# Moving a few prologue and loop instructions of a one-core linear-attention block, with a second buffer for q's exponentials

## The chip, the cores and the metric

The kernel runs on one core of one Trainium2 chip. The metric is the device time of one execution in microseconds (us). The engines are named as in the profile: PE is the matrix engine (PEld its weight loads), DVE the vector engine, ACT the scalar engine, POOL the GpSimd engine, and SP the engine that issues most DMA transfers. Each works through its own list of instructions in order, and they meet only at semaphores.

## What is computed

`x` is 8 batches of 256 tokens of 256 features, in float32, with 16 heads of 16 features. `cond` gives each batch a row of 256, used as the embedding and as the gate. Masks play no part.

```python
xn = layer_norm(x, norm_g, norm_b)
q = softmax((xn @ Wq + bq).reshape(B, T, H, dh), axis=-1)   # over the 16 features of a head
k = softmax((xn @ Wk + bk).reshape(B, T, H, dh), axis=1)    # over the 256 tokens
v = (xn @ Wv + bv).reshape(B, T, H, dh)
ctx = einsum('bnhd,bnhl->bhdl', k, v)
y = einsum('bnhd,bhdl->bnhl', q, ctx).reshape(B, T, D)
scale, shift = split(silu(emb) @ emb_W + emb_b, 2)
h = layer_norm(y, sn_g, sn_b) * (1 + scale) + shift
out = x + gate * (silu(h) @ out_W + out_b)
```

## The kernel before, in words

One batch is one step of a software pipeline, and the order of each engine's list is written out by hand. The batch is two tiles of 128 tokens (T = 2) and two blocks of 128 features (C = 2). Weights and the operands beside them are split into a high part in the rounded matmul type and a low part that holds the rest, so a projection is three passes: hi by hi, hi by lo, lo by hi.

The path of batch b through the engines:

- **x side.** DVE takes the batch statistics (`stats_x`, L495 and L498). ACT adds eps and negates the mean (`moments_x`, L765 and L766). POOL raises to the power -1/2 (`power_x`, L911 and L914) and writes the normalised rows into `xhat` (`normalise_x`, L921). There is one `xhat` buffer, so `normalise_x(b)` waits until PE has transposed batch b-1. PE transposes it (`transpose_x`, L230), ACT and DVE split it into `xt_hi` (L736) and `xt_lo` (L507).
- **k, q, v.** PE projects k (L281 to L284), DVE takes its maximum (L524), ACT the exponential (`exp_k`, L749), PE transposes it and ACT copies it to `ek_tok` (`copy_ek`, L787). q is projected to tokens, DVE subtracts each head's maximum (`q_max` L534, `q_shift` L541), PE transposes it into the bank `ps_x` (`transpose_q`, L343), and ACT takes the exponential into `eq` (`exp_q`, L793). v is copied to `v_tok` (L781).
- **context and y.** PE builds the context (L361), DVE scales it by the reciprocal sums into the block diagonal `ctx_bd` (`mask_context`, L553; `mask_rec`, L760 on ACT, makes the mask), PE multiplies it with `eq` (`attend`, L374), DVE divides into `y` (`scale_y`, L560 and L564) and takes its statistics. ACT makes its moments (`moments_y`, L772 and L774), POOL the normalised `yhat` (`power_y` L937 and L940, `normalise_y` L948).
- **output.** PE transposes `yhat` (`transpose_y`, L387), ACT and DVE apply the affine map and silu, PE multiplies by out_W (`project_out`), DVE gates, and POOL adds. `residual(r)` on POOL (L957 and L959) folds gate times out_b into `x_all`; `add_residual` (L966) adds the rest and releases the store.

Step b of the loop (b = 1 to 6) runs on PE as `project_k(b)`, `transpose_q(b-1)`, `project_v(b)` (or `project_out(b-5)`), `transpose_x(b+1)`, `transpose_y(b-2)` from b = 2 on, `attend(b-1)`, `project_v(b)` where it was not done, `transpose_ek(b)`, `project_q(b)`, `context(b)`. A prologue does batch 0 and prepares the weights; after the loop batch 7 is finished in halves.

Four places of this order matter here. `stats_x(2)` stands on DVE after `k_reciprocal(0)` and `stats_x(3)` after `k_max(1)`. `moments_x(2)` stands on ACT after `mask_rec(0)` and `moments_x(3)` in step 1. The high part of out_W (`wo_hi`, L877) is made by ACT at the end of step 1, and the low part (`wo_lo`, L1010) by POOL in step 1 ahead of `power_y(0)`. And `eq` is one buffer, so an exponential of q waits until the attend of the batch before has read it:

```python
def exp_q(b):
    act.wait_ge(qt_mm, b + 1)
    if b >= 1:
        act.wait_ge(y_mm, b)
```

After the loop ACT's list reads `copy_v(7)`, `exp_q(7)`, `copy_ek(7)`, `mask_rec(7)`; PE's reads `transpose_q(7)`, `transpose_ek(7)`, `attend(6)`, `context(7)`, `transpose_y(5)`, `attend(7)`.

Of the kernel before, what the change touches and what calls it, by code (L numbers as in the profile page):

```python
# [19 lines left out]
def linear_attention_block(nc, x, cond, wq, wk, wv, emb_w, out_w, out_b, vectors, bqv, out):  # L20
# [6 lines left out]
    B, N, D = x.shape  # L27
    T, C = N // P, D // P
    DH = D // HEADS
    HC = P // DH  # L30
    W = DH + 1
# [5 lines left out]
    with ctx:  # L37
        def sb(name, shape, dt=F32):
            return ctx.enter_context(nc.sbuf_tensor(name, shape, dt))
# [56 lines left out]
        ek_tok = sb("ek_tok", [P, T, D])  # L96
        qmax = sb("qmax", [P, T, HEADS])
        q_sh = sb("q_sh", [P, T, D])
        eq = sb("eq", [P, C, N])
        v_tok = sb("v_tok", [P, T, D])  # L100
        ctx_bd = sb("ctx_bd", [P, C, HC, W])
        qrec = sb("qrec", [P, T, HEADS])
# [109 lines left out]
        def _(pe):  # L212
            mm = nc.tensor.matmul
# [151 lines left out]
            def attend(b):  # L365
                pe.wait_ge(eq_done, b + 1)
                pe.wait_ge(ctx_bd_done, b + 1)
                if b == 0:
                    pe.wait_ge(den_done, 2)
                if b == L:  # L370
                    pe.wait_ge(y_done, L)
                for t in range(T):
                    for h in range(C):
                        ins = mm(ps_y[:, t, h * HC * W:(h + 1) * HC * W], eq[:, h, t * P:(t + 1) * P],  # L374
                                 ctx_bd[:, h, :, :], start=True, stop=True)
                    if t == T - 1 or b == L:
                        ins.then_inc(y_mm, 1)
# [113 lines left out]
        def _(dve):  # L491
            def stats_x(b):
                dve.wait_ge(x_in[x_part[b]], 16)
                for t in range(T):
                    dve.bn_stats(st1[:, b, t, :], x_all[:, b, t, :]).then_inc(st1_done, 1)  # L495
                dve.wait_ge(st1_done, 2 * (b + 1))
                for t in range(T):
                    dve.bn_aggr(mv1[:, b, t, :], st1[:, b, t, :]).then_inc(mv1_done, 1)  # L498
                if b < 1:
                    dve.wait_ge(mv1_done, 2 * (b + 1))  # L500
                    dve.tensor_scalar(ve1[:, b, :], mv1[:, b, :, 1], EPS, None, ALU.add).then_inc(ve0_done, 1)

# [14 lines left out]
            def weight_lo(n):  # L517
                dve.wait_ge(w_hi_done[n], 1)
                dve.tensor_tensor(w_lo[n][:, :, :], w_f[n][:, :, :], w_hi[n][:, :, :].bitcast(F32),
                                  ALU.subtract).then_inc(w_lo_done[n], 1)  # L520
# [137 lines left out]
            weight_lo("v")  # L658
            k_max(0)
            weight_lo("q")  # L660
            split_x(1)
            q_max(0)
            q_shift(0)
            k_reciprocal(0)
            stats_x(2)
            dve.wait_ge(emb_mm, 1)
            dve.scalar_tensor_tensor(out=emb_o[:, :, :],
                                     in0=ps_s[:, 0, 0:2 * C * B].rearrange("p (j b) -> p j b", b=B), scalar=0.5,
# [6 lines left out]
            for b in range(1, B):  # L675
                k_max(b)
                if b == 1:
                    dve.wait_ge(emb_h_done, 1)
                    dve.tensor_tensor(h_scale[:, :, :].rearrange("p b c -> p c b"), scale_h[:, :, :],
                                      sng_v.unsqueeze(2).to_broadcast([P, C, B]), ALU.mult).then_inc(affine_done, 1)  # L680
                    dve.tensor_tensor(shift_h[:, :, :], scale_h[:, :, :],
                                      snb_v.unsqueeze(2).to_broadcast([P, C, B]), ALU.mult).then_inc(emb_h_done, 1)
                    stats_x(3)
                    dve.wait_ge(emb_h_done, 2)
                    dve.scalar_tensor_tensor(out=h_bias[:, :, :].rearrange("p b c -> p c b"),
                                             in0=emb_o[:, C:2 * C, :], scalar=0.5, in1=shift_h[:, :, :],
                                             op0=ALU.mult, op1=ALU.add).then_inc(affine_done, 1)
                if b >= 3:
                    split_s(b - 3)
                if b + 3 < B:  # L690
                    stats_x(b + 3)
                if b == L:
                    break
                if b >= LAG:
                    gate_o(b - LAG)
                split_x(b + 1)
                scale_y(b - 1)
                stats_y(b - 1)
                k_reciprocal(b)
                variance_y(b - 1)  # L700
                q_max(b)
                q_shift(b)
                mask_context(b)
                if b >= 2:
                    silu(b - 2)
# [25 lines left out]
        def _(act):  # L731
# [20 lines left out]
            def mask_rec(b):  # L752

                act.wait_ge(krec_done, b + 1)
                if b == 0:
                    act.wait_ge(mask_done, 3)
                else:
                    act.wait_ge(ctx_bd_done, b)
                for h in range(C):
                    nc.scalar.activation(rec_mask[:, h, :], head_mask[:, :, 0], ACT.Identity,  # L760
                                         scale=krec[:, h:h + 1]).then_inc(rec_mask_done, 1)
# [21 lines left out]
            def copy_ek(b):  # L783
                act.wait_ge(ekt_mm, b + 1)
                if b >= 1:
                    act.wait_ge(ctx_mm, b)
                nc.scalar.activation(ek_tok[:, :, :], ps_t[:, :, :], ACT.Identity).then_inc(ek_tok_done, 1)  # L787

            def exp_q(b):
                act.wait_ge(qt_mm, b + 1)  # L790
                if b >= 1:
                    act.wait_ge(y_mm, b)
                nc.scalar.activation(eq[:, :, :], ps_x[:, :, :], ACT.Exp).then_inc(eq_done, 1)  # L793

            def tanh_h(b):
                act.wait_ge(yt_mm, b + 1)
# [54 lines left out]
            copy_v(0)  # L851
            hi_x(1)
            copy_ek(0)
            mask_rec(0)
            moments_x(2)

            for b in range(1, L):
                if b >= 3:
                    hi_s(b - 3)
                exp_q(b - 1)  # L860
                exp_k(b)
                if b == 1:
                    moments_x(3)
                hi_x(b + 1)
                if b + 3 < B:
                    moments_x(b + 3)
                if b >= 2:
                    tanh_h(b - 2)
                copy_v(b)
                copy_ek(b)  # L870
                mask_rec(b)
                moments_y(b - 1)
                if b >= 2:
                    half_h(b - 2)
                else:
                    act.wait_ge(w_in["o"], 16)
                    nc.scalar.activation(w_hi["o"][:, :, :], w_raw["o"][:, :, :],  # L877
                                         ACT.Identity).then_inc(w_hi_done["o"], 1)
                if b == 2:
                    act.wait_ge(affine_done, 2)  # L880
                    nc.scalar.activation(h_full[:, :, :], h_scale[:, L - 2:B, :], ACT.Identity,
                                         scale=2.0).then_inc(full_done, 1)
                    nc.scalar.activation(h_full_bias[:, :, :], h_bias[:, L - 2:B, :], ACT.Identity,
                                         scale=2.0).then_inc(full_done, 1)
# [20 lines left out]
        def _(pool):  # L905
# [61 lines left out]
                                        ALU.add).then_inc(res_done, 1)  # L967


            res_at = {2: (0,), 3: (1,), 4: (2,), 5: (3, 4), 6: (5, 6)}  # L970

            nc.gpsimd.memset(ones[:, :], 1.0).then_inc(ones_done, 1)
            nc.gpsimd.memset(minus_half[:, :], -0.5).then_inc(half_done, 1)
# [23 lines left out]
            normalise_x(1)  # L997
            power_x(2)
            normalise_x(2)

            for b in range(1, L):
                if b == 1:
                    power_x(3)
                if b + 2 < B:
                    normalise_x(b + 2)
                if b + 3 < B:
                    power_x(b + 3)
                if b == 1:
                    pool.wait_ge(w_hi_done["o"], 1)
                    nc.gpsimd.tensor_tensor(w_lo["o"][:, :, :], w_raw["o"][:, :, :], w_hi["o"][:, :, :].bitcast(F32),  # L1010
                                            ALU.subtract).then_inc(w_lo_done["o"], 1)
                    pool.wait_ge(gate_in, 32)
                for r in res_at.get(b, ()):
                    residual(r)
                power_y(b - 1)
                normalise_y(b - 1)
                if b >= LAG:
                    add_residual(b - LAG)
# [32 lines left out]
```

## Time and profile before

| what | value |
|---|---|
| median of 3 runs | 96.29 us (96.25 to 96.58) |
| the profiled execution | 96.37 us |
| its span, first to last instruction | 94.6 us |
| PE busy, share of the span | 86.5 us, 91% |
| DVE busy | 69.6 us, 74% |
| POOL busy | 59.4 us, 63% |
| ACT busy | 55.1 us, 58% |
| chain of work that ended last: PE / POOL / issue | 56% / 21% / 14% |
| granted PE clock | 9 tenths or more in all 40 slices |

The busy times are sums over the span, so they do not tell at which place an engine is waited for. The timeline rows give for each instruction its start, its duration, and in brackets the idle time of its engine just before it, with the instruction whose end is taken to have ended that idle time. A row of windows gives a stretch, its length, the busy time of PE, PEld, DVE, ACT and POOL in it with the number of instructions, the granted PE clock as a share of full speed, the busy share of the DMA engines, and GB/s. Durations of matmuls are modelled, and those of POOL are rough.

### The profile page before, as it was taken

How to read it: one execution, taken by the hardware profiler on the slowest of the kernel's cores; microseconds unless marked ns; L12 is line 12 of the kernel's file. 1: busy time of each engine (PE TensorE's matmuls, PEld its weight loads, DVE VectorE, ACT ScalarE, POOL GpSimd, SP SyncE). 2: the span in 40 equal slices, each digit the busy share in tenths (PEclk: the TensorE clock that was granted, in tenths of full speed). 3: DMA queues.
4: the chain of work that ended last, by engine and by line, in shares of the span. 5: the costliest groups of instructions: out<-in, count | busy, mean ns of one | idle time of the engine just before them, and what ended most of it. 6: DMA issues, size and time to landing. Idle time of an engine off the chain costs nothing.

```text
span 94.6 us, 2070 instructions
## 1 busy us (share of the span) xinstructions
PE 86.5 (91%) x690; PEld 83.4 (88%) x690; DVE 69.6 (74%) x178; ACT 55.1 (58%) x153; POOL 59.4 (63%) x103
## 2 busy tenths in 40 slices
PE   5999999995999799999999999999999958999930
PEld 5977799994999699999999999999999847999920
DVE  0537891798797289889979978596868644999870
ACT  2405347256856667996797694758466439429300
POOL 6440083028909997399479759999969500688980
PEclk9999999999999999999999999999999999999999
DMA  2999996000000000000000000002000200000566
GB/s 43 297 325 337 387 419 249 0 7 0 0 3 0 7 3 0 0 3 0 0 7 0 0 0 0 7 0 111 0 0 0 111 0 7 7 0 0 222 233 210
DMA packets 4188, 7.09 MB, mean 75 GB/s; under 512 B 465, under 2 KB 1873, under 8 KB 4050
## 3 DMA queue, kind: packets, MB, share of 16 engines
q1 hardware_dynamic: 3744, 6.69, 19.9%
q10 hardware_dynamic: 434, 0.28, 1.0%
q8 instruction: 5, 0.08, 0.3%
q14 instruction: 5, 0.04, 0.2%
HBM read 4.87 MB, written 2.10 MB: 74 GB/s over the span
## 4 chain that ended last, share of the span: by engine, by line
PE 56%; POOL 21%; issue 14%; DVE 2%; POOLq 1%; ACT 1%; ACTq 0%
POOL x_all L966 6%; PE ps_y L374 5%; PE ps_y L361 4%; PE ps_v L291 4%; PE ps_x L230 4%; PE ps_v L295 4%; PE ps_k L217 4%; PE ps_v L293 4%; POOL yhat L948 3%; PE ps_s L387 3%; PE ps_q L295 3%; PE ps_q L291 2%; PE ps_q L293 2%; POOL xhat L921 2%; PE ps_t L331 2%
## 5 line engine op out<-in xcount | busy, mean ns | idle before, releaser
L911 POOL TENSOR_TENSOR rstd<-ve,minus_half 128x2 f32<-128x2 f32 x8 | 5.6, 697 | 12.3 <-ACT nm L766 12.0
L921 POOL TENSOR_SCALAR xhat<-x_all,rstd,nmr 128x256 f32<-128x256 f32 x14 | 8.1, 586 | 5.2 <-PE ps_x L230 4.8
L959 POOL TENSOR_TENSOR x_all<-x_all,gob 128x512 f32<-128x512 f32 x8 | 10.2, 1281 | 0.6
L507 DVE SCALAR_TENSOR_TENSOR xt_lo<-ps_x,xt_hi 128x512 fp32r<-128x512 f32 x8 | 5.5, 692 | 6.3 <-ACT xt_hi L736 6.3
L966 POOL TENSOR_TENSOR x_all<-o_g,x_all 128x512 f32<-128x512 f32 x7 | 8.8, 1289 | 0.5 <-DVE o_g L594 0.5
L374 PE MATMUL ps_y<-ctx_bd,eq 128*128 128x136 f32 x64 | 8.8, 281 | 0.1
L495 DVE BATCH_NORM_STATS2 st<-x_all 128x6 f32<-128x256 f32 x16 | 6.0, 414 | 3.4 <-DMA x_all<-in_x 3.4
L374 PEld LDWEIGHTS ps_y<-ctx_bd,eq 128*128 128x128 f32 x64 | 8.0, 191 | 0.3 <-issue 0.3
L948 POOL TENSOR_SCALAR yhat<-y,rstd,nmr 128x256 f32<-128x256 f32 x14 | 7.7, 556 | 0.7
L281 PE MATMUL ps_k<-xt_hi,wk_hi 128*128 128x256 f32 x28 | 7.9, 305 | 0.0
L749 ACT ACTIVATE ek<-ps_k,nkmax 128x256 f32<-128x256 f32 x16 | 7.4, 477 | 0.7 <-DVE nkmax L524 0.7
L534 DVE TENSOR_REDUCE qmax<-ps_q 128x32 f32<-128x512 f32 x8 | 5.4, 675 | 3.2 <-PE ps_q L295 3.2
L361 PE MATMUL ps_y<-v_tok,ek_tok 128*128 128x128 f32 x56 | 7.4, 275 | 0.0
L781 ACT ACTIVATE v_tok<-ps_v 128x512 f32<-128x512 f32 x8 | 4.8, 596 | 4.3 <-PE ps_v L295 4.3
L282 PE MATMUL ps_k<-xt_hi,wk_lo 128*128 128x256 f32 x28 | 7.3, 280 | 0.0
L760 ACT ACTIVATE rec_mask<-head_mask,krec 128x8 f32<-128x8 f32 x16 | 4.0, 302 | 5.5 <-DVE krec L530 5.5
L291 PE MATMUL ps_q<-wq_hi,xt_hi 128*128 128x256 f32 x32 | 7.0, 301 | 0.0
L291 PE MATMUL ps_v<-wv_hi,xt_hi 128*128 128x256 f32 x32 | 7.0, 298 | 0.0
L361 PEld LDWEIGHTS ps_y<-v_tok,ek_tok 128*128 128x128 f32 x56 | 6.8, 191 | 0.0
L295 PE MATMUL ps_v<-wv_lo,xt_hi 128*128 128x256 f32 x32 | 6.4, 281 | 0.0
L295 PE MATMUL ps_q<-wq_lo,xt_hi 128*128 128x256 f32 x32 | 6.4, 281 | 0.0
L293 PE MATMUL ps_v<-wv_hi,xt_lo 128*128 128x256 f32 x32 | 6.4, 281 | 0.0
(166 smaller groups left out, 278.9 us busy)
## 6 DMA issues: line engine op xcount, KB each, us to landing
out<-x_all SPq DMA_DIRECT2D x7, 256.0 KB, 2.0
x_all<-in_x SPq DMA_DIRECT2D x1, 1024.0 KB, 8.7
gate_bc<-in_cond SPq DMA_DIRECT2D x1, 1024.0 KB, 9.8
x_all<-in_x SPq DMA_DIRECT2D x2, 256.0 KB, 3.8
emb_sb<-in_emb_W SPq DMA_DIRECT2D x1, 512.0 KB, 5.8
x_all<-in_x SPq DMA_DIRECT2D x1, 512.0 KB, 6.2
wk_raw<-in_Wk SPq DMA_DIRECT2D x1, 256.0 KB, 3.0
wv_raw<-in_Wv SPq DMA_DIRECT2D x1, 256.0 KB, 4.7
```

The source lines that it names most:

```text
L281: mm(ps_k[:, h, :], w_hi["k"][:, c, cols], xt_hi[:, par, c, :], start=(c == 0), stop=False)
L282: mm(ps_k[:, h, :], w_lo["k"][:, c, cols], xt_hi[:, par, c, :], start=False, stop=False)
L291: mm(dst, hi(c), w_hi[n][:, c, :], start=(c == 0), stop=False)
L293: mm(dst, lo(c), w_hi[n][:, c, :], start=False, stop=False)
L295: ins = mm(dst, hi(c), w_lo[n][:, c, :], start=False, stop=(c == C - 1))
L361: ins = mm(dst[:, h, :], ek_tok[:, t, cols], v_tok[:, t, cols], start=(t == 0), stop=(t == T - 1))
L374: ins = mm(ps_y[:, t, h * HC * W:(h + 1) * HC * W], eq[:, h, t * P:(t + 1) * P], ctx_bd[:, h, :, :], start=True, stop=True)
L749: nc.scalar.activation(ek[:, h, :], ps_k[:, h, :], ACT.Exp, bias=nkmax[:, h:h + 1], accum_out=ksum[:, h:h + 1]).then_inc(ek_done, 1)
L921: ins = nc.gpsimd.tensor_scalar(xhat[:, t, :], x_all[:, b, t, :], rstd1[:, b, t:t + 1], nmr1[:, b, t:t + 1], ALU.mult, ALU.add)
L948: nc.gpsimd.tensor_scalar(yhat[:, t, :], y[:, b % 2, t, :], rstd2[:, b % 2, t:t + 1], nmr2[:, b % 2, t:t + 1], ALU.mult, ALU.add).then_inc ...
L959: nc.gpsimd.tensor_tensor(x_all[:, b, :, :], x_all[:, b, :, :], gob[:, :].unsqueeze(1).to_broadcast([P, T, D]), ALU.add).then_inc(xres_don ...
L966: nc.gpsimd.tensor_tensor(x_all[:, b, :, :], o_g[:, b % 4, :, :], x_all[:, b, :, :], ALU.add).then_inc(res_done, 1)
```

## The change

`eq` gets two buffers, used by the parity of the batch, and `exp_q(b)` waits for the attend of batch b-2 instead of b-1. `stats_x(2)` and `stats_x(3)` go on DVE between `weight_lo("q")` and `split_x(1)`. On ACT `moments_x(2)`, `moments_x(3)` and `wo_hi` go ahead of `mask_rec(0)`. On POOL `power_x(3)` and `wo_lo` stand at the end of the prologue. The table `res_at` gives residuals 0 to 4 to steps 1 to 5, one each; steps 6 and the end are as they were.

```diff
@@ -96,7 +96,7 @@
         ek_tok = sb("ek_tok", [P, T, D])
         qmax = sb("qmax", [P, T, HEADS])
         q_sh = sb("q_sh", [P, T, D])
-        eq = sb("eq", [P, C, N])
+        eq = sb("eq", [P, 2, C, N])
         v_tok = sb("v_tok", [P, T, D])
         ctx_bd = sb("ctx_bd", [P, C, HC, W])
         qrec = sb("qrec", [P, T, HEADS])
@@ -371,7 +371,7 @@
                     pe.wait_ge(y_done, L)
                 for t in range(T):
                     for h in range(C):
-                        ins = mm(ps_y[:, t, h * HC * W:(h + 1) * HC * W], eq[:, h, t * P:(t + 1) * P],
+                        ins = mm(ps_y[:, t, h * HC * W:(h + 1) * HC * W], eq[:, b % 2, h, t * P:(t + 1) * P],
                                  ctx_bd[:, h, :, :], start=True, stop=True)
                     if t == T - 1 or b == L:
                         ins.then_inc(y_mm, 1)
@@ -658,11 +658,12 @@
             weight_lo("v")
             k_max(0)
             weight_lo("q")
+            stats_x(2)
+            stats_x(3)
             split_x(1)
             q_max(0)
             q_shift(0)
             k_reciprocal(0)
-            stats_x(2)
             dve.wait_ge(emb_mm, 1)
             dve.scalar_tensor_tensor(out=emb_o[:, :, :],
                                      in0=ps_s[:, 0, 0:2 * C * B].rearrange("p (j b) -> p j b", b=B), scalar=0.5,
@@ -680,7 +681,6 @@
                                       sng_v.unsqueeze(2).to_broadcast([P, C, B]), ALU.mult).then_inc(affine_done, 1)
                     dve.tensor_tensor(shift_h[:, :, :], scale_h[:, :, :],
                                       snb_v.unsqueeze(2).to_broadcast([P, C, B]), ALU.mult).then_inc(emb_h_done, 1)
-                    stats_x(3)
                     dve.wait_ge(emb_h_done, 2)
                     dve.scalar_tensor_tensor(out=h_bias[:, :, :].rearrange("p b c -> p c b"),
                                              in0=emb_o[:, C:2 * C, :], scalar=0.5, in1=shift_h[:, :, :],
@@ -788,9 +788,9 @@
 
             def exp_q(b):
                 act.wait_ge(qt_mm, b + 1)
-                if b >= 1:
-                    act.wait_ge(y_mm, b)
-                nc.scalar.activation(eq[:, :, :], ps_x[:, :, :], ACT.Exp).then_inc(eq_done, 1)
+                if b >= 2:
+                    act.wait_ge(y_mm, b - 1)
+                nc.scalar.activation(eq[:, b % 2, :, :], ps_x[:, :, :], ACT.Exp).then_inc(eq_done, 1)
 
             def tanh_h(b):
                 act.wait_ge(yt_mm, b + 1)
@@ -851,16 +851,17 @@
             copy_v(0)
             hi_x(1)
             copy_ek(0)
+            moments_x(2)
+            moments_x(3)
+            act.wait_ge(w_in["o"], 16)
+            nc.scalar.activation(w_hi["o"][:, :, :], w_raw["o"][:, :, :], ACT.Identity).then_inc(w_hi_done["o"], 1)
             mask_rec(0)
-            moments_x(2)
 
             for b in range(1, L):
                 if b >= 3:
                     hi_s(b - 3)
                 exp_q(b - 1)
                 exp_k(b)
-                if b == 1:
-                    moments_x(3)
                 hi_x(b + 1)
                 if b + 3 < B:
                     moments_x(b + 3)
@@ -872,10 +873,6 @@
                 moments_y(b - 1)
                 if b >= 2:
                     half_h(b - 2)
-                else:
-                    act.wait_ge(w_in["o"], 16)
-                    nc.scalar.activation(w_hi["o"][:, :, :], w_raw["o"][:, :, :],
-                                         ACT.Identity).then_inc(w_hi_done["o"], 1)
                 if b == 2:
                     act.wait_ge(affine_done, 2)
                     nc.scalar.activation(h_full[:, :, :], h_scale[:, L - 2:B, :], ACT.Identity,
@@ -967,7 +964,7 @@
                                         ALU.add).then_inc(res_done, 1)
 
 
-            res_at = {2: (0,), 3: (1,), 4: (2,), 5: (3, 4), 6: (5, 6)}
+            res_at = {1: (0,), 2: (1,), 3: (2,), 4: (3,), 5: (4,), 6: (5, 6)}
 
             nc.gpsimd.memset(ones[:, :], 1.0).then_inc(ones_done, 1)
             nc.gpsimd.memset(minus_half[:, :], -0.5).then_inc(half_done, 1)
@@ -997,18 +994,17 @@
             normalise_x(1)
             power_x(2)
             normalise_x(2)
+            power_x(3)
+            pool.wait_ge(w_hi_done["o"], 1)
+            nc.gpsimd.tensor_tensor(w_lo["o"][:, :, :], w_raw["o"][:, :, :], w_hi["o"][:, :, :].bitcast(F32),
+                                    ALU.subtract).then_inc(w_lo_done["o"], 1)
 
             for b in range(1, L):
-                if b == 1:
-                    power_x(3)
                 if b + 2 < B:
                     normalise_x(b + 2)
                 if b + 3 < B:
                     power_x(b + 3)
                 if b == 1:
-                    pool.wait_ge(w_hi_done["o"], 1)
-                    nc.gpsimd.tensor_tensor(w_lo["o"][:, :, :], w_raw["o"][:, :, :], w_hi["o"][:, :, :].bitcast(F32),
-                                            ALU.subtract).then_inc(w_lo_done["o"], 1)
                     pool.wait_ge(gate_in, 32)
                 for r in res_at.get(b, ()):
                     residual(r)
```

How the lists stand, first DVE at the end of the prologue, as a difference (`+` is the change). `st1` and `mv1` are the statistics of x, `xt_lo` is `split_x(1)`, `krec` is `k_reciprocal(0)`, and the line numbers of the change are those of its own file:

```order
 L524 TENSOR_REDUCE nkmax<-ps_k 128x2
 L519 TENSOR_TENSOR wq_lo<-wq_f,wq_hi 128x512
+L495 BN_STATS st1<-x_all 128x6 x2
+L498 BN_AGGR mv1<-st1 128x2 x2
+L495 BN_STATS st1<-x_all 128x6 x2
+L498 BN_AGGR mv1<-st1 128x2 x2
 L507 SCALAR_TENSOR_TENSOR xt_lo<-ps_x,xt_hi 128x512
 L534 TENSOR_REDUCE qmax<-ps_q 128x32
 L541 TENSOR_TENSOR q_sh<-ps_q,qmax 128x512
 L530 RECIPROCAL krec<-ksum 128x2
-L495 BN_STATS st1<-x_all 128x6 x2
-L498 BN_AGGR mv1<-st1 128x2 x2
```

Both pairs of statistics now stand ahead of the split of batch 1; the second one came from behind `k_max(1)`, further down the list.

ACT at the same place; `ek_tok` is `copy_ek(0)`, `rec_mask` is `mask_rec(0)`, `eq` is `exp_q(0)`, `ek` is `exp_k(1)`:

```order
 L787 ACTIVATE ek_tok<-ps_t 128x512
-L760 ACTIVATE rec_mask<-head_mask,krec 128x8 x2
 L765 ACTIVATE ve1<-mv1,eps_c 128x2
 L766 ACTIVATE nm1<-mv1 128x2
+L765 ACTIVATE ve1<-mv1,eps_c 128x2
+L766 ACTIVATE nm1<-mv1 128x2
+L857 ACTIVATE wo_hi<-wo_raw 128x512
+L760 ACTIVATE rec_mask<-head_mask,krec 128x8 x2
 L793 ACTIVATE eq<-ps_x 128x512
 L749 ACTIVATE ek,ksum<-ps_k,nkmax 128x256 x2
-L765 ACTIVATE ve1<-mv1,eps_c 128x2
-L766 ACTIVATE nm1<-mv1 128x2
```

Five instructions now run ahead of `mask_rec(0)`, and none of them is left between `exp_k(1)` and the split of batch 2.

POOL from `normalise_x(2)` (the first `xhat`) to `normalise_y(0)` (`yhat`). Before:

```order
L921 TENSOR_SCALAR xhat<-x_all,rstd1,nmr1 128x256 x2
L911 TENSOR_TENSOR rstd1<-ve1,minus_half 128x2
L914 TENSOR_TENSOR nmr1<-nm1,rstd1 128x2
L921 TENSOR_SCALAR xhat<-x_all,rstd1,nmr1 128x256 x2
L911 TENSOR_TENSOR rstd1<-ve1,minus_half 128x2
L914 TENSOR_TENSOR nmr1<-nm1,rstd1 128x2
L1010 TENSOR_TENSOR wo_lo<-wo_raw,wo_hi 128x512
L937 TENSOR_TENSOR rstd2<-ve2,minus_half 128x2
L940 TENSOR_TENSOR nmr2<-nm2,rstd2 128x2
L948 TENSOR_SCALAR yhat<-y,rstd2,nmr2 128x256 x2
```

In the change:

```order
L918 TENSOR_SCALAR xhat<-x_all,rstd1,nmr1 128x256 x2
L908 TENSOR_TENSOR rstd1<-ve1,minus_half 128x2
L911 TENSOR_TENSOR nmr1<-nm1,rstd1 128x2
L999 TENSOR_TENSOR wo_lo<-wo_raw,wo_hi 128x512
L918 TENSOR_SCALAR xhat<-x_all,rstd1,nmr1 128x256 x2
L908 TENSOR_TENSOR rstd1<-ve1,minus_half 128x2
L911 TENSOR_TENSOR nmr1<-nm1,rstd1 128x2
L954 TENSOR_TENSOR gob<-gate_bc,outb_bc 128x256
L956 TENSOR_TENSOR x_all<-x_all,gob 128x512
L934 TENSOR_TENSOR rstd2<-ve2,minus_half 128x2
L937 TENSOR_TENSOR nmr2<-nm2,rstd2 128x2
L945 TENSOR_SCALAR yhat<-y,rstd2,nmr2 128x256 x2
```

`wo_lo` moved from between batch 4's power and `power_y(0)` to a place ahead of `normalise_x(3)`, and the two instructions of `residual(0)` now stand ahead of `power_y(0)`.

## Rows read from the trace of the kernel before

**Rows 1.** windows of steps 1, 2 and 4: span, then busy us (instructions) of each engine.
```profile
18.40:27.02 8.62, 7.60 (x67) 7.40 (x66) 7.55 (x31) 4.97 (x17) 4.82 (x10) 1.00 0.01 2
27.02:35.77 8.75, 8.07 (x72) 7.83 (x70) 6.29 (x17) 6.00 (x20) 7.12 (x11) 1.00 0.01 4
...
43.58:51.43 7.85, 7.85 (x71) 7.85 (x70) 7.19 (x19) 6.43 (x21) 5.91 (x11) 1.00 0.01 2
```

**Rows 2.** timeline of PE, those steps: start us, us, instruction [idle before <-releaser].
```profile
22.95 0.66 PE L230 MATMUL ps_x<-ident,xhat 128*128 128x128 f32 x4 [1.02 <-POOL xhat L921]
...
31.68 0.66 PE L387 MATMUL ps_s<-ident,yhat 128*128 128x128 f32 x4 [0.68 <-POOL yhat L948]
...
46.95 0.60 PE L230 MATMUL ps_x<-ident,xhat 128*128 128x128 f32 x4
```

**Rows 3.** timelines of ACT (first three rows) and POOL, prologue to step 1.
```profile
16.47 0.61 ACT L787 ACTIVATE ek_tok<-ps_t 128x512 f32<-128x512 f32 x1
19.31 0.50 ACT L760 ACTIVATE rec_mask<-head_mask,krec 128x8 f32<-128x8 f32 x2 [2.23 <-DVE krec L530]
...
27.43 0.19 ACT L774 ACTIVATE nm<-mv 128x2 f32<-128x2 f32 x1
...
20.71 0.69 POOL L911 TENSOR_TENSOR rstd<-ve,minus_half 128x2 f32<-128x2 f32 x1 [5.73 <-ACT nm L766]
...
21.78 1.11 POOL L921 TENSOR_SCALAR xhat<-x_all,rstd,nmr 128x256 f32<-128x256 f32 x2
...
28.22 1.29 POOL L1010 TENSOR_TENSOR wo_lo<-wo_raw,wo_hi 128x512 fp32r<-128x512 f32 x1 [2.22 <-ACT wo_hi L877]
...
30.53 1.09 POOL L948 TENSOR_SCALAR yhat<-y,rstd,nmr 128x256 f32<-128x256 f32 x2
```

**Rows 4.** timeline of DVE, end of the prologue.
```profile
16.62 0.69 DVE L507 SCALAR_TENSOR_TENSOR xt_lo<-ps_x,xt_hi 128x512 fp32r<-128x512 f32 x1 [2.07 <-ACT xt_hi L736]
```

**Rows 5.** windows of one residual (POOL), one stats_x (DVE), one moments_x (ACT).
```profile
41.87:43.96 2.09, 2.09 (x21) 2.09 (x20) 2.02 (x8) 1.51 (x7) 2.01 (x3) 1.00 0.00 0
21.37:22.32 0.95, 0.55 (x5) 0.35 (x3) 0.92 (x6) 0.95 (x4) 0.77 (x4) 1.00 0.00 0
20.24:20.56 0.32, 0.32 (x5) 0.32 (x4) 0.32 (x3) 0.32 (x3) 0.00 (x0) 1.00 0.00 0
```

**Rows 6.** page: DMA slices; DMA issue to landing, us; SP timeline of that issue.
```profile
DMA  2999996000000000000000000002000200000566
...
x_all<-in_x SPq DMA_DIRECT2D x1, 512.0 KB, 6.2
...
4.21 0.37 SPq L188 DMA_DIRECT2D x_all<-in_x  x1
```

**Rows 7.** timelines of PE, ACT, DVE and POOL where the loop's last context is built.
```profile
75.03 0.65 PE L343 MATMUL ps_x<-ident,q_sh 128*128 128x128 f32 x4
77.14 0.60 ACT L793 ACTIVATE eq<-ps_x 128x512 f32<-128x512 f32 x1 [1.59 <-PE ps_y L374]
77.48 0.69 DVE L564 TENSOR_TENSOR y<-ps_y,qrec 128x512 f32<-128x512 f32 x1
77.64 0.59 ACT L787 ACTIVATE ek_tok<-ps_t 128x512 f32<-128x512 f32 x1
78.33 1.13 PE L361 MATMUL ps_k<-v_tok,ek_tok 128*128 128x128 f32 x8 [1.28 <-issue]
79.50 0.42 DVE L553 TENSOR_TENSOR ctx_bd<-ps_k,rec_mask 128x256 f32<-128x256 f32 x1 [1.33 <-PE ps_k L361]
...
80.95 0.24 POOL L930 TENSOR_SCALAR ve<-mv 128x2 f32<-128x2 f32 x1 [6.11 <-DVE mv L578]
```

**Rows 8.** timelines of POOL and DVE where both read SBUF at once.
```profile
13.47 1.51 POOL L921 TENSOR_SCALAR xhat<-x_all,rstd,nmr 128x256 f32<-128x256 f32 x2
...
13.82 0.73 DVE L519 TENSOR_TENSOR wq_lo<-wq_f,wq_hi 128x512 fp32r<-128x512 f32 x1
...
22.32 0.14 DVE L685 SCALAR_TENSOR_TENSOR h_bias<-emb_o,shift_h 128x16 f32<-128x16 f32 x1
```

## The prediction, made before the change was run

> **What bounds the kernel now.** I read the windows of the loop's steps first, a step running from one `project_k` to the next. In step 4 PE is busy for all of its 7.85 us, while DVE (7.19), ACT (6.43) and POOL (5.91) have room [rows 1]: from there on PE sets the pace, and nothing that other engines do less of can show. Steps 1 and 2 are different. Step 1 takes 8.62 us with 7.60 busy, though it has one transpose fewer than step 4 (`transpose_y` starts in step 2), and step 2 takes 8.75 with 8.07 busy [rows 1]. PE's timeline names the two holes: `transpose_x(2)` starts at 22.95 after 1.02 us of waiting for POOL's `xhat`, and `transpose_y(0)` at 31.68 after 0.68 us of waiting for POOL's `yhat` [rows 2].
>
> Next, why POOL was late. It stood idle for 5.73 us until 20.71, waiting for ACT's moments of batch 2 [rows 3]. ACT made them only after `mask_rec(0)`, which itself waited 2.23 us, to 19.31, for `krec` [rows 3], and DVE took the statistics only after that `krec`. The data did not hold this up: the list orders did. The second hole is of the same kind. POOL waited 2.22 us for `wo_hi` and spent 1.29 on `wo_lo` ahead of `yhat` [rows 3], though ACT's moments of y were done at 27.62 [rows 3], before `wo_lo` began at 28.22.
>
> Last, the end of the loop. `context(7)` starts at 78.33 after 1.28 us that the profile puts down to "issue" [rows 7]. Just ahead of it ends `copy_ek(7)` (77.64 + 0.59 = 78.23), one of its inputs, and `copy_ek(7)` stood behind `exp_q(7)`, which waited 1.59 us for `attend(6)` because `eq` was one buffer [rows 7]. All that follows hangs on this: `mask_context(7)` waits 1.33 for the context, the last whole batch's variance comes behind it on DVE, and POOL waits 6.11 us for that, to 80.95 [rows 7].
>
> **The change, part by part.** *Statistics 2 and 3 in the prologue.* DVE had a hole of 2.07 us just ahead of `split_x(1)` at 16.62 [rows 4]. A `stats_x` takes 0.95 [rows 5], so two take 1.90 and fit, with 0.17 to spare. The batches' transfer is issued at 4.21 and takes 6.2 [rows 6], so it is in at about 10.4, four us before the hole opens at 14.55. Cost: nothing. Without that cover it would be up to 1.90, all on `split_x(1)`.
>
> *Moments 2 and 3 and `wo_hi` on ACT.* `copy_ek(0)` ends at 17.08 and `mask_rec(0)` could not start before 19.31 [rows 3]. Into these 2.23 us go two moments of 0.32 [rows 5] and `wo_hi`, which I take at the 0.61 of `copy_ek`, a copy of as many elements [rows 3]: 1.25 in all, so ACT is free again at about 18.3. The wait for out_W is over by then: the DMA engines are idle from the eighth slice on, that is from 7 x 94.6 / 40 = 16.6 [rows 6], before `wo_hi` begins at about 17.7. Cost: nothing while that holds; without it, whatever out_W comes later than 18.7.
>
> *POOL in the prologue.* With the moments of batch 2 there at about 17.5, the power and `xhat(2)` (21.78 - 20.71 = 1.07, then 1.11 [rows 3]) are done at about 19.7. In step 4 `transpose_x` starts 46.95 - 43.58 = 3.37 after the step [rows 1, 2], so in step 1 PE comes to it at 18.40 + 3.37 = 21.77. It finds `xhat` ready and starts 22.95 - 21.77 = **1.18 earlier**. The bounds are the 1.02 of the recorded wait and 1.24, which adds the 0.06 that four transposes take longer after a wait (0.66 for 0.60 [rows 2]). POOL goes on with the power of batch 3 (1.07) to 20.8 and `wo_lo` (1.29) to 22.1. PE's transpose that frees `xhat` ends at about 22.4, so `wo_lo` is hidden.
>
> *Residual 0 in step 1.* This is the part that could take something back: it puts 2.09 us of POOL [rows 5] ahead of `power_y(0)`. POOL runs `xhat(3)` from 22.4 to 23.5, the power of batch 4 to 24.6, the residual to 26.7. The moments of y, 1.18 earlier, come at 27.62 - 1.18 = 26.4, so the residual delays `power_y(0)` by some 0.3. `yhat(0)` is then done at 26.7 + 1.07 + 1.11 = 28.9. PE cannot reach `transpose_y(0)` before it has begun `transpose_x(3)`, at (27.02 - 1.18) + 3.37 = 29.2. So the second hole closes too: step 2 takes step 4's 7.85 for its 8.75, **0.90 earlier** (the recorded wait alone is 0.68; nothing if POOL is late). The wait for the gate's broadcast, moved along with it, is over: by the slices every load is in by 16.6 [rows 6]. In steps 3 to 5 POOL has one residual instead of one or two, and PE is the bound there: nothing either way.
>
> *Two buffers for q's exponentials.* In the loop the old wait was for an attend of the step before, long past: nothing. At the end `exp_q(7)` now waits for `transpose_q(7)`, which ends at 75.03 + 0.65 = 75.68, and starts at about 75.72. `copy_ek(7)` follows 0.50 later as before (77.14 to 77.64), at 76.2 or with `transpose_ek(7)`, by 76.3; it ends by 76.8 to 76.9, and `context(7)` starts 0.1 later, when `attend(6)` leaves PE. It ends 1.13 later, at about 78.0. What is late next: DVE's `y` runs from 77.48 to 78.17 [rows 7] in front of `mask_context(7)`. So that one starts at about 78.1 instead of 79.50, and everything behind it, the statistics, POOL's last `yhat` and the five adds at the end, comes **1.40 earlier**. The bounds are 0, if another wait has its end there, and the 1.45 by which `context(7)` itself moves.
>
> *The sum.* 1.18 + 0.90 + 1.40 = 3.48. The profiled execution took 96.37, 1.77 beyond its span, and gives 96.37 - 3.48 = 92.89. The median of the runs shown is 0.08 lower, so in their terms **92.8 us**.
>
> *A row and a rule on POOL beside DVE.* While DVE subtracted two SBUF operands of 512 columns (from 13.82), POOL's `xhat` took 1.51 [rows 8] instead of 1.11 [rows 3]; DVE's `h_bias`, two SBUF operands of 16 columns, took only 0.14 in the middle of POOL's `xhat(2)` [rows 8], so a small one was not held. In the change `wo_lo` runs from 20.8 to 22.1, where DVE has three such small ones ahead of the next `stats_x`; by the row they cost nothing. The Trainium skill, page "SBUF — State Buffer", section "Who interferes with whom", states that a DVE instruction with two SBUF inputs and a GpSimd instruction that reads SBUF exclude each other for the whole instruction, the second one waiting. By that rule DVE would be held until 22.1, its next `stats_x` (0.95) would end at about 23.2 against a `split_x(2)` due at 23.0, and the sum would be up to 0.2 smaller, 93.0; the first row agrees with the rule, the `h_bias` row does not.
>
> **The rivals.** *POOL is late for `yhat(0)`.* If step 1's new queue on POOL runs slower than its rows, as `xhat(1)` did by 0.40 [rows 8], the margin of 29.2 - 28.9 = 0.3, and the 0.60 for which `transpose_x(3)` runs [rows 2], go, and hole two stays, in the worst case whole: 92.8 + 0.90 = **93.7**. For it: the thin margin. Against it: no DVE instruction with two large SBUF operands stands in that stretch.
>
> *The end of the loop gains nothing.* "Issue" is no named wait [rows 7]; if something else holds `context(7)`, or the chain behind it is held again, 92.8 + 1.40 = **94.2**. Against it: the 0.1 between the end of `copy_ek(7)` and PE's start fits a hand-over. This is also the case in which that part of the change does not do what it says.
>
> *Slower.* The moved statistics put DVE's wait for batches 2 and 3 ahead of `split_x(1)`, `q_max(0)` and all of step 1. If that transfer came in later than 14.7, each us more would delay the whole kernel by one. It eats the 3.48 at a landing of 18.2 and makes the kernel 0.5% slower at 18.7: there **96.8**. Against it: 10.4 by its own row [rows 6], and nothing of the loads is reordered.
>
> **How the numbers follow.** The forecast has 0.74, POOL late 0.11, the end unmoved 0.08, slower 0.02, and 0.05 goes to smaller losses of up to 0.9 spread over several of these covers. The forecast's own range is 92.4 to 93.2: 0.4 below for the upper bounds of the terms (1.24 and 1.45, together 0.11 more) and the spread of the runs shown, 0.33; 0.4 above for the recorded waits as lower bounds (0.16 and 0.22 less). Alone it holds less than 8 in 10, so the range reaches to POOL late, **92.4 to 93.8**; the end unmoved stays out. About 0.5% is what a measurement of this kernel can tell from no change. All cases but the slower one are more than 2% faster, so faster has 0.96, the same 0.02, slower 0.02.
>
> **What would show it.** Right: PE's waits ahead of `transpose_x(2)` and `transpose_y(0)` gone and steps 1 and 2 at about 7.4 and 7.85; `split_x(1)` still at 16.6; `context(7)` straight behind `attend(6)`, and `mask_context(7)` behind `y` with no idle time; the last five adds starting about 3.5 earlier than before. Wrong: a wait of PE for `yhat` in step 2 (POOL late), a hole of over 1 us ahead of `context(7)` (the second buffer hides nothing), DVE waiting for a DMA ahead of its statistics, or a new wait inside steps 3 to 6.

## The result, and the profile after

| | before | after |
|---|---|---|
| median of 4 runs | 96.27 us (96.20 to 96.58) | 92.56 us (92.47 to 92.86) |
| the profiled execution, its span | 96.37, 94.6 | 92.86, 91.1 |
| start of step 1, 2, 3 | 18.40, 27.02, 35.77 | 18.41, 25.83, 33.66 |
| start of step 6 | 69.98 | 67.89 |
| POOL's last variance (`power_y(6)`) | 80.95 | 77.44 |

The ratio is 0.9614, with a 95% interval of 0.9583 to 0.9645: 3.7 us less. A second set of runs, beside the experiments below, gave 92.66 us and 0.9626 (0.9606 to 0.9646). One remark for the section on experiments: in the one with out_W's parts put back, half of the executions had a lower mean granted PE clock (0.97 to 0.98, for 0.99 to 1.00), the profiled one among them, and its ratio is taken from the others.

The windows of the changed kernel for steps 1, 2 and 4, against [rows 1] (length, then busy time of PE, PEld, DVE, ACT, POOL, the granted clock, DMA share, GB/s):

```profile
18.41:25.83 7.42, 7.42 (x67) 7.42 (x66) 6.70 (x23) 4.18 (x13) 6.30 (x12) 1.00 0.00 0
25.83:33.66 7.83, 7.83 (x72) 7.83 (x70) 6.25 (x17) 5.33 (x19) 6.29 (x11) 1.00 0.01 4
41.49:49.34 7.85, 7.85 (x72) 7.85 (x70) 7.19 (x19) 6.43 (x21) 6.22 (x11) 1.00 0.01 2
```

PE is now busy for the whole of each. Step 1 fell from 8.62 to 7.42 us, step 2 from 8.75 to 7.83, and step 4 has the same 7.85.

PE's timeline, against [rows 2, 7]:

```profile
21.79 0.60 PE L230 MATMUL ps_x<-ident,xhat 128*128 128x128 f32 x4
22.22 1.09 PE L374 MATMUL ps_y<-ctx_bd,eq 128*128 128x136 f32 x8
...
29.64 0.60 PE L387 MATMUL ps_s<-ident,yhat 128*128 128x128 f32 x4
...
67.89 0.37 PE L281 MATMUL ps_k<-xt_hi,wk_hi 128*128 128x256 f32 x1
...
74.81 1.13 PE L361 MATMUL ps_k<-v_tok,ek_tok 128*128 128x128 f32 x8
```

There is no bracket, so no wait, on `transpose_x(2)`, on `transpose_y(0)`, or on the loop's last context. The row at 67.89 is the start of step 6.

ACT's timeline, in the prologue, at the high part of batch 2's split (`xt_hi`), and where `exp_q(7)` and `copy_ek(7)` stand, against [rows 3, 7]:

```profile
17.53 0.63 ACT L857 ACTIVATE wo_hi<-wo_raw 128x512 fp32r<-128x512 f32 x1
19.33 0.50 ACT L760 ACTIVATE rec_mask<-head_mask,krec 128x8 f32<-128x8 f32 x2 [1.17 <-DVE krec L530]
...
22.42 0.60 ACT L736 ACTIVATE xt_hi<-ps_x 128x512 fp32r<-128x512 f32 x1 [0.34 <-PE ps_x L230]
...
73.62 0.60 ACT L793 ACTIVATE eq<-ps_x 128x512 f32<-128x512 f32 x1 [0.16 <-PE ps_x L343]
74.12 0.59 ACT L787 ACTIVATE ek_tok<-ps_t 128x512 f32<-128x512 f32 x1
```

`wo_hi` lies wholly in front of `mask_rec(0)`, which still waits 1.17 us for `krec` and starts at 19.33, where it started before (19.31). `exp_q(7)` no longer waits for an attend, only 0.16 us for its own transpose.

POOL's timeline from `xhat(2)` to `yhat(0)`, and at the end, against [rows 3, 7]:

```profile
18.52 1.09 POOL L918 TENSOR_SCALAR xhat<-x_all,rstd,nmr 128x256 f32<-128x256 f32 x2
...
20.50 1.29 POOL L999 TENSOR_TENSOR wo_lo<-wo_raw,wo_hi 128x512 fp32r<-128x512 f32 x1
22.57 1.09 POOL L918 TENSOR_SCALAR xhat<-x_all,rstd,nmr 128x256 f32<-128x256 f32 x2 [0.78 <-PE ps_x L230]
...
27.68 1.09 POOL L945 TENSOR_SCALAR yhat<-y,rstd,nmr 128x256 f32<-128x256 f32 x2
...
77.44 0.24 POOL L927 TENSOR_SCALAR ve<-mv 128x2 f32<-128x2 f32 x1 [4.69 <-DVE mv L578]
...
82.07 6.25 POOL L963 TENSOR_TENSOR x_all<-o_g,x_all 128x512 f32<-128x512 f32 x5 [0.49 <-DVE o_g L594]
```

`xhat(2)` starts 3.26 us earlier than before, `wo_lo` fits ahead of `xhat(3)`, and `yhat(0)` is done at 27.68 + 1.09 = 28.77, 0.87 before PE asks for it. Each end of the chain has moved along, down to the five adds, 3.52 us earlier than before. In the kernel before, PE began step 6 and POOL the five adds here:

```profile
69.98 0.37 PE L281 MATMUL ps_k<-xt_hi,wk_hi 128*128 128x256 f32 x1
...
85.59 6.25 POOL L966 TENSOR_TENSOR x_all<-o_g,x_all 128x512 f32<-128x512 f32 x5 [0.50 <-DVE o_g L594]
```

DVE's timeline, with the embedding's three small instructions (L680, L682, L685), and where the last context is scaled:

```profile
16.64 0.69 DVE L507 SCALAR_TENSOR_TENSOR xt_lo<-ps_x,xt_hi 128x512 fp32r<-128x512 f32 x1 [0.22 <-ACT xt_hi L736]
...
20.95 0.87 DVE L680 TENSOR_TENSOR h_scale<-scale_h,vec 128x16 f32<-128x16 f32 x1
21.74 0.16 DVE L682 TENSOR_TENSOR shift_h<-scale_h,vec 128x16 f32<-128x16 f32 x1
21.94 0.18 DVE L685 SCALAR_TENSOR_TENSOR h_bias<-emb_o,shift_h 128x16 f32<-128x16 f32 x1
22.03 0.74 DVE L495 BATCH_NORM_STATS2 st<-x_all 128x6 f32<-128x256 f32 x2
...
23.05 0.69 DVE L507 SCALAR_TENSOR_TENSOR xt_lo<-ps_x,xt_hi 128x512 fp32r<-128x512 f32 x1
...
75.38 0.69 DVE L564 TENSOR_TENSOR y<-ps_y,qrec 128x512 f32<-128x512 f32 x1
75.99 0.41 DVE L553 TENSOR_TENSOR ctx_bd<-ps_k,rec_mask 128x256 f32<-128x256 f32 x1
```

Three things stand here. `split_x(1)` starts at 16.64 after 0.22 us of waiting, as against 16.62 after 2.07 [rows 4]: the hole is filled almost to the brim. `mask_context(7)` follows `y` with no wait, 0.61 us after its start. And `h_scale`, 16 columns, takes 0.87 us, until 21.82, while POOL's `wo_lo` (20.50 + 1.29) ends at 21.79.

### The profile page after: what moved, and what is told of

It is laid out like the page before. It is cut to its first block, busy times and chain, and to the rows that moved or that the text cites. A ratio compares the mean times of both kernels' runs of the same rounds, so it can differ in the third digit from the quotient of the medians.

```text
span 91.1 us, 2069 instructions
## 1 busy us (share of the span) xinstructions
PE 85.9 (94%) x690; PEld 83.4 (92%) x690; DVE 70.4 (77%) x178; ACT 54.8 (60%) x153; POOL 59.3 (65%) x103
## 4 chain that ended last, share of the span: by engine, by line
PE 71%; POOL 14%; issue 9%; POOLq 1%; ACT 1%; ACTq 0%
PE ps_y L374 6%; PE ps_y L361 6%; POOL x_all L963 6%; PE ps_v L291 5%; PE ps_v L295 5%; PE ps_v L293 5%; PE ps_x L230 4%; PE ps_k L217 4%; PE ps_k L284 3%; PE ps_k L281 3%; PE ps_k L282 3%; PE ps_q L295 3%; PE ps_q L293 3%; PE ps_q L291 3%; PE ps_t L331 3%
## 5 line engine op out<-in xcount | busy, mean ns | idle before, releaser
L908 POOL TENSOR_TENSOR rstd<-ve,minus_half 128x2 f32<-128x2 f32 x8 | 5.6, 695 | 8.8 <-ACT nm L766 8.6
L934 POOL TENSOR_TENSOR rstd<-ve,minus_half 128x2 f32<-128x2 f32 x7 | 4.9, 704 | 3.0 <-ACT nm L774 2.9
```

## The experiments

Each was timed beside the kernel before on the same chip; ratios are against that. The theory was the prediction's: three holes on PE's path, made by list order and by one buffer, each a term of its own, with the rest of the moved work hidden. The first four runs undo or do one part alone, the next three push on POOL in step 1, and the last three are about what POOL and DVE do to each other there.

**One buffer for q's exponentials again**

```diff
-        eq = sb("eq", [P, 2, C, N])
+        eq = sb("eq", [P, C, N])
...
-                if b >= 2:
-                    act.wait_ge(y_mm, b - 1)
+                if b >= 1:
+                    act.wait_ge(y_mm, b)
...
```

> The change with one buffer for q's exponentials again, everything else as in the change. If copy_ek(7) queued behind exp_q(7) is what held context(7): 1.4 us slower than the change, 92.56 + 1.4 = 94.0, with context(7) starting about 1.4 after attend(6) leaves PE. If something else held it (the rival of the end that gains nothing): 92.6.

Measured: 94.08 us, ratio 0.9784 (0.9765 to 0.9802), so 1.4 to 1.6 slower than the change by the medians and ratios of its two sets of runs. Its timelines of ACT and PE:

```profile
74.95 0.60 ACT L793 ACTIVATE eq<-ps_x 128x512 f32<-128x512 f32 x1 [1.59 <-PE ps_y L374]
75.45 0.59 ACT L787 ACTIVATE ek_tok<-ps_t 128x512 f32<-128x512 f32 x1
76.14 1.13 PE L361 MATMUL ps_k<-v_tok,ek_tok 128*128 128x128 f32 x8 [1.28 <-issue]
```

The wait of 1.59 us for the attend is back on `exp_q(7)`, `copy_ek(7)` comes behind it, and PE has the 1.28 of "issue" again. The unnamed wait of [rows 7] was this one.

**Two buffers for q's exponentials alone**, in the kernel before: the same lines the other way round.

> The kernel before with the two buffers for q's exponentials alone. If the end of the loop is a term by itself: 96.27 - 1.4 = 94.85, both holes of steps 1 and 2 unchanged (1.0 and 0.7 us). If it only pays when the two earlier holes are closed: 96.3.

Measured: 94.84 us, 0.9864 (0.9848 to 0.9879). PE's timeline:

```profile
22.86 0.66 PE L230 MATMUL ps_x<-ident,xhat 128*128 128x128 f32 x4 [1.02 <-POOL xhat L921]
...
31.59 0.66 PE L387 MATMUL ps_s<-ident,yhat 128*128 128x128 f32 x4 [0.69 <-POOL yhat L948]
...
76.81 1.13 PE L361 MATMUL ps_k<-v_tok,ek_tok 128*128 128x128 f32 x8
```

Both early holes stand as they were, and the last context starts without a wait, 6.92 us after step 6 began (69.89) instead of 8.35. The term stands by itself.

**Statistics, moments and power of batches 2 and 3 alone**, in the kernel before:

```diff
             weight_lo("q")
+            stats_x(2)
+            stats_x(3)
             split_x(1)
...
             copy_ek(0)
+            moments_x(2)
+            moments_x(3)
             mask_rec(0)
-            moments_x(2)
...
             normalise_x(2)
+            power_x(3)
...
```

> The kernel before with only the statistics, moments and power of batches 2 and 3 moved to the prologue. The lists' order made hole one: step 1 falls from 8.6 to 7.4 us and the time by 1.2 to 95.1; hole two stays at 0.7 to 0.9, because out_W's parts still stand ahead of yhat(0). If POOL is late for another reason than the order of the statistics: 96.3.

Measured: 95.09 us, 0.9897 (0.9868 to 0.9926). PE's timeline has these two waits and none in step 1, which takes 7.41:

```profile
30.18 0.66 PE L387 MATMUL ps_s<-ident,yhat 128*128 128x128 f32 x4 [0.66 <-POOL yhat L947]
...
76.83 1.13 PE L361 MATMUL ps_k<-v_tok,ek_tok 128*128 128x128 f32 x8 [1.28 <-issue]
```

**out_W's parts alone**, in the kernel before:

```diff
             copy_ek(0)
+            act.wait_ge(w_in["o"], 16)
+            nc.scalar.activation(w_hi["o"][:, :, :], w_raw["o"][:, :, :], ACT.Identity).then_inc(w_hi_done["o"], 1)
             mask_rec(0)
...
             normalise_x(2)
+            pool.wait_ge(w_hi_done["o"], 1)
+            nc.gpsimd.tensor_tensor(w_lo["o"][:, :, :], w_raw["o"][:, :, :], w_hi["o"][:, :, :].bitcast(F32),
+                                    ALU.subtract).then_inc(w_lo_done["o"], 1)
...
```

> The kernel before with only out_W's two parts moved to the prologue. Hole one stays (1.0 us), hole two closes, since yhat(0) is then done at about 28.9 to 29.9 and PE gets there at 30.8: 96.27 - 0.9 = 95.4. If hole two came from the late step 1 rather than from out_W's parts: 96.3.

Measured: 95.38 us, 0.9921 (0.9904 to 0.9937). PE's timeline:

```profile
23.14 0.66 PE L230 MATMUL ps_x<-ident,xhat 128*128 128x128 f32 x4 [1.02 <-POOL xhat L919]
```

The hole of step 1 stays, that of step 2 is gone (7.84 us), although step 1 is as late as before: its cause was out_W's parts ahead of `yhat(0)` (the wait for `wo_hi` and `wo_lo` itself, which this run moves together), not the late start. By their ratios the three parts alone give 1.31, 0.99 and 0.76 us, 3.06 together, by the traces' steps 1.43, 1.21 and 0.91, 3.55. The whole change measured 3.6 to 3.7 us by its ratios and 3.55 by the same steps of its trace. So by the traces the three terms add up. By the ratios 0.5 to 0.7 us is missing, where the three intervals come to 0.35 either way, taken as independent, and that of the change to 0.2 to 0.3; the loop's start alone varies between 18.0 and 18.7 from one profile to the next. These runs do not settle whether that rest is real.

**The old table of residuals** in the change, with the change itself timed again beside it:

```diff
-            res_at = {1: (0,), 2: (1,), 3: (2,), 4: (3,), 5: (4,), 6: (5, 6)}
+            res_at = {2: (0,), 3: (1,), 4: (2,), 5: (3, 4), 6: (5, 6)}
```

> The change once more, as the measure for the runs beside it: 92.5 to 92.8.

> The change with the old table of residuals (none in step 1, two in steps 5 and 6). PE is the bound from step 2 on and POOL has room: the same as the change, within 0.2. If the even spread of residuals is worth something: slower by up to the 2.1 us of one residual. If residual 0 ahead of power_y(0) costs something: faster by some tenths.

Measured: 92.59 us, 0.9625 (0.9604 to 0.9645), the change again 92.66 us, 0.9626. The even spread of residuals gives nothing and costs nothing.

**Residuals 0 and 1 both in step 1**

```diff
-            res_at = {1: (0,), 2: (1,), 3: (2,), 4: (3,), 5: (4,), 6: (5, 6)}
+            res_at = {1: (0, 1), 2: (2,), 3: (3,), 4: (4,), 5: (5,), 6: (6,)}
```

> The change with residuals 0 and 1 both in step 1, then one a step. One more residual of 2.09 us ahead of power_y(0) moves yhat(0) from 28.8 to 30.9, past PE's transpose_y(0) at 29.64: a wait of PE of about 1.2 us, 92.56 + 1.25 = 93.8. If POOL's lateness in step 1 is hidden whatever its size: 92.6.

Measured: 94.18 us, 0.9786 (0.9769 to 0.9802), 1.5 slower than the change. PE's timeline:

```profile
30.96 0.66 PE L387 MATMUL ps_s<-ident,yhat 128*128 128x128 f32 x4 [1.28 <-POOL yhat L945]
```

POOL's place in step 1 is not free whatever is put there: one residual fits and leaves 0.87 us of margin, and the 2.09 of the next does not fit into that. The wait is 1.28 for the 1.2 expected; step 2 is 9.35 us long, 1.52 more than the change's, where 1.25 was expected.

**out_W's parts back in step 1**, behind the change's residual table:

```diff
-            act.wait_ge(w_in["o"], 16)
-            nc.scalar.activation(w_hi["o"][:, :, :], w_raw["o"][:, :, :], ACT.Identity).then_inc(w_hi_done["o"], 1)
             mask_rec(0)
...
                 if b == 1:
+                    pool.wait_ge(w_hi_done["o"], 1)
+                    nc.gpsimd.tensor_tensor(w_lo["o"][:, :, :], w_raw["o"][:, :, :], w_hi["o"][:, :, :].bitcast(F32),
+                                            ALU.subtract).then_inc(w_lo_done["o"], 1)
                     pool.wait_ge(gate_in, 32)
```

> The change with out_W's two parts back in step 1 (wo_hi after moments_y(0) on ACT, wo_lo on POOL ahead of the residual and power_y(0)). wo_lo runs at about 27.0 to 28.3, residual 0 to 30.4, yhat(0) is done at 32.5 for a transpose_y(0) due at 29.64: 92.56 + 2.9 = 95.5. If only hole two of the kernel before comes back: 92.56 + 0.9 = 93.5.

Measured: 0.9957 (0.9939 to 0.9974), 95.8 us by that ratio, 3.2 slower than the change where 2.9 was expected; the profiled execution took 97.10. POOL's timeline:

```profile
26.67 1.29 POOL L1008 TENSOR_TENSOR wo_lo<-wo_raw,wo_hi 128x512 fp32r<-128x512 f32 x1 [2.42 <-ACT wo_hi L876]
...
28.74 1.27 POOL L958 TENSOR_TENSOR x_all<-x_all,gob 128x512 f32<-128x512 f32 x1
...
31.05 1.09 POOL L947 TENSOR_SCALAR yhat<-y,rstd,nmr 128x256 f32<-128x256 f32 x2
```

`wo_lo`, the residual and `yhat(0)` stand one behind the other as expected, and `yhat(0)` is done at 32.14. So the two moves depend on each other: with `wo_lo` in step 1, PE waits 2.73 us for `yhat(0)` when the residual stands there too, and 0.66 when it does not (the run with the statistics alone), so the residual of 2.09 costs its full length.

**The three small instructions moved out of `wo_lo`'s way**

```diff
                 mask_context(b)
+                if b == 1:
+                    dve.wait_ge(emb_h_done, 1)
+                    dve.tensor_tensor(h_scale[:, :, :].rearrange("p b c -> p c b"), scale_h[:, :, :],
...
```

> The change with DVE's three small instructions on the embedding (h_scale, shift_h, h_bias, 16 columns) moved from step 1's start to behind mask_context(1). In the change h_scale takes 0.87 us and ends with POOL's wo_lo. If it was held by wo_lo: it takes under 0.25 in its new place and stats_x(4) starts at about 21.0 instead of 22.0, with the time the same as the change within 0.2, since split_x(2) waits for ACT until 23.05 either way. If the 0.87 is the instruction's own: it takes 0.87 there too.

Measured: 92.75 us, 0.9639 (0.9626 to 0.9653), the same as the change. DVE's timeline, `stats_x(4)` and `h_scale`:

```profile
21.19 0.74 DVE L495 BATCH_NORM_STATS2 st<-x_all 128x6 f32<-128x256 f32 x2
...
27.59 0.17 DVE L696 TENSOR_TENSOR h_scale<-scale_h,vec 128x16 f32<-128x16 f32 x1
```

The 0.87 was not the instruction's own: 0.17 here, where POOL has only an instruction of 2 columns beside it. `stats_x(4)` starts 2.53 us into step 1, for 3.62 in the change. And the 0.87 had cost no time.

**A longer POOL instruction ahead of `wo_lo`**, an add of 1024 columns whose result is not used, with the old table of residuals so that POOL keeps its room; then the same **with the three small instructions moved away** as above:

```diff
...
             power_x(3)
+            nc.gpsimd.tensor_tensor(spare[:, :, :, :], x_all[:, 2:4, :, :], x_all[:, 2:4, :, :], ALU.add)
             pool.wait_ge(w_hi_done["o"], 1)
...
```

> The change with the old table of residuals and an added POOL instruction of 1024 columns over SBUF, whose result is not used, ahead of wo_lo, so that POOL reads SBUF from about 20.5 to 24.4; POOL's own work still fits (yhat(0) at about 28.6 for 29.64). If a DVE instruction with two small SBUF operands is held by a POOL instruction that reads SBUF: h_scale takes about 2.1 us, split_x(2) is 1.2 to 2.5 late, and the time 93.6 to 94.8. If small ones are not held, as the prediction took from h_bias: 92.6.

> The same long POOL instruction, with DVE's three small instructions behind mask_context(1), out of its way. If the hold on them is the only thing that the long instruction costs: the time of the change, 92.5 to 92.8. If POOL's queue itself is late: as slow as with them in place.

Measured: 93.92 us, 0.9774 (0.9744 to 0.9803), and with the small ones moved 92.63 us, 0.9629 (0.9613 to 0.9646), the time of the change. In the first of the two, POOL's timeline:

```profile
20.07 1.89 POOL L999 TENSOR_TENSOR spare<-x_all 128x1024 f32<-128x1024 f32 x1
21.92 1.29 POOL L1001 TENSOR_TENSOR wo_lo<-wo_raw,wo_hi 128x512 fp32r<-128x512 f32 x1
```

DVE's, with the three small instructions, the statistics and the split of batch 2:

```profile
20.52 1.47 DVE L681 TENSOR_TENSOR h_scale<-scale_h,vec 128x16 f32<-128x16 f32 x1
21.91 0.16 DVE L683 TENSOR_TENSOR shift_h<-scale_h,vec 128x16 f32<-128x16 f32 x1
22.11 1.13 DVE L686 SCALAR_TENSOR_TENSOR h_bias<-emb_o,shift_h 128x16 f32<-128x16 f32 x1
23.16 0.74 DVE L496 BATCH_NORM_STATS2 st<-x_all 128x6 f32<-128x256 f32 x2
...
24.11 0.66 DVE L508 SCALAR_TENSOR_TENSOR xt_lo<-ps_x,xt_hi 128x512 fp32r<-128x512 f32 x1
```

and PE's, at `context(1)`:

```profile
25.90 1.13 PE L362 MATMUL ps_y<-v_tok,ek_tok 128*128 128x128 f32 x8 [1.15 <-DVE y L565]
```

`h_scale` lasts until 21.99, POOL's long add until 21.96; `h_bias` lasts until 23.24, `wo_lo` until 23.21. Between the two POOL instructions `shift_h` slipped through in 0.16. The expectation had `h_scale` at about 2.1, since it gave the two POOL instructions 3.9 us (20.5 to 24.4), and they took 3.14. Behind them `split_x(2)` is late, `y` is late, and PE waits 1.15 us for it. With the small ones out of the way, DVE's timeline of the second kernel:

```profile
20.89 0.74 DVE L496 BATCH_NORM_STATS2 st<-x_all 128x6 f32<-128x256 f32 x2
...
27.29 0.19 DVE L697 TENSOR_TENSOR h_scale<-scale_h,vec 128x16 f32<-128x16 f32 x1
```

The statistics start 2.53 us into step 1, for 5.18 in the first kernel, and POOL's long instruction costs nothing. So the whole 1.3 to 1.4 us of the first kernel (by medians and by ratios) is the hold on two instructions of 16 columns.

## Why the prediction was right, point by point

- **The three terms.** Step 1 gave 1.20 for 1.18, step 2 0.92 for 0.90, and the end (start of step 6 to POOL's last variance, 10.97 to 9.55) 1.42 for 1.40. Start of the loop, steps 3 to 5 and the rest after the last variance moved by 0.03 in all. The profiled execution came to 92.86 for 92.89. The single-part runs show each term by its own hole.
- **The median.** 92.56 and 92.66 for 92.8: the profiled execution of after lies 0.3 above its median, that of before 0.1 above.
- **Covers.** DVE's two statistics left 0.22 us for the 0.17 foreseen, ACT was done with `wo_hi` at 18.16 for 18.3, POOL with `wo_lo` at 21.79 for 22.1, and `yhat(0)` at 28.77 for 28.9. None of them shows as a wait of PE. The rival of a late POOL did not come about, and the margin was 0.87, since the prediction counted only to the start of `transpose_x(3)`.
- **The residual.** Costing it at nothing was right, and the run with two of them shows that the cover named was the real one and how far it reaches.
- **The end.** The rival that "issue" hides another wait fell with the one-buffer run. What was named as late next, DVE's `y` in front of `mask_context(7)`, is what it now follows; `context(7)` itself ends only 0.05 before that, at 74.81 + 1.13 = 75.94.
- **The step that failed** is the row against the rule. The prediction took from `h_bias` (0.14 us during POOL's `xhat(2)`, [rows 8]) that a small DVE instruction with two SBUF operands is not held by POOL, and called the rule's cost a possible 0.2. The Trainium skill, page "SBUF — State Buffer", section "Who interferes with whom", has the two exclude each other for the whole instruction, and the traces agree: `h_scale` took 0.87 us beside `wo_lo` and 1.47 beside the long add, `h_bias` 1.13 beside `wo_lo` in that run, and `h_scale` 0.17 and 0.19 away from them. The rule's timing was also right, DVE's next statistics ending at 23.06 for 23.2. Of the possible 0.2 nothing was left: `split_x(2)`, due at 22.42 + 0.60 = 23.02 by ACT's end, started at 23.05, and PE lost nothing. That the forecast stood although its reason (no hold) was wrong is luck: DVE was held for just about the time that it had to spare. Why `h_bias` got through before is read, not tested: it started at 22.32, and `xhat(2)` is two instructions of half of 1.11 each from 21.78, so it came at their hand-over, as `shift_h` did in the run with the long add. The kernels with q's two buffers alone and with out_W's parts alone have the same row (0.14, beside an `xhat(2)` of 1.11 that began 0.54 before), so they do not exclude the other reading, that an `xhat` holds no small instruction.

## What to carry to other kernels

Where one engine is full in the steady part of a pipeline, look at its first steps and its drain one by one: a wait there can be the order of another engine's list, as in two of the three holes here, or one buffer too few, as in the third, and work whose data came early can go into that engine's idle time of the prologue. Such a hole is filled by arithmetic, instruction by instruction, and the margin left behind it is part of the result: here one more residual or one longer POOL instruction took back 1.5 and 1.4 us. An instruction that is too small to count can still keep its engine until another engine's instruction ends, as `h_scale` did for 1.47 us with its 16 columns: DVE and POOL met there without a semaphore between them.

## What the runs showed of the hardware that was not expected

**A recorded wait of PE was worth more than its length.** Closing 1.02 us gave 1.20, closing 0.68 gave 0.92, making 1.28 cost 1.52 (two residuals) and making 1.15 cost 1.38 (the long add, step 1 of 8.80 us for 7.42). In the trace after, `transpose_x(2)` is recorded as 0.60 us long, but the attend behind it starts 0.43 after it: the recorded end lies 0.17 behind the point from which PE went on, and the first group after a wait takes 0.06 longer [rows 2]. These two make up 0.23, against the 0.18 to 0.24 found; that they are the reason is worked out, not tested. The prediction had taken the first two prices from the lengths of steps (1.18 and 0.90); the expectation of the run with two residuals, which went by the wait, came out too low.

**After a wait of 2.73 us PE's clock fell.** In the profiled execution with out_W's parts back in step 1, PE waited that long, and then ran slower. PE's timeline:

```profile
32.20 1.11 PE L387 MATMUL ps_s<-ident,yhat 128*128 128x128 f32 x4 [2.73 <-POOL yhat L947]
33.10 2.02 PE L374 MATMUL ps_y<-ctx_bd,eq 128*128 128x136 f32 x8
```

and the windows before and behind the wait, with the granted clock as the third figure from the end:

```profile
25.50:29.00 3.50, 3.50 (x33) 3.50 (x32) 3.17 (x8) 2.44 (x10) 2.25 (x3) 1.00 0.01 2
33.00:34.00 1.00, 1.00 (x6) 1.00 (x5) 0.00 (x0) 0.65 (x2) 0.92 (x3) 0.50 0.07 16
34.00:35.00 1.00, 1.00 (x6) 1.00 (x6) 0.00 (x0) 0.86 (x2) 0.92 (x3) 0.50 0.03 8
36.00:37.00 1.00, 1.00 (x10) 1.00 (x10) 0.97 (x4) 0.50 (x1) 0.18 (x1) 1.00 0.00 0
```

The granted clock was 1.00 ahead of the wait, 0.50 at 33 to 35 us (the lower of the two levels, 1.2 GHz), and 1.00 again at 36; the attend took 2.02 us for 1.09. Step 2 became 12.44 us long, 4.61 more than the change's, for a wait of 2.73. That the wait brought the fall is not shown: this is the only trace with so long a wait in the loop. In the profiles with a wait of 1.02, 1.15 or 1.28 us the granted clock stays at 0.9 or more in every slice from there to the end of the loop.
